# The per-channel weights of the first sampling layer: from one wide VectorE product to diagonal matmuls

## The edit

The nine channel-weight columns are made into nine diagonal matrices once (`wk`). TensorE turns the nine taps of a tile into three banks, ScalarE copies the 128 x 1152 turned samples to SBUF, and TensorE multiplies them by the diagonals and sums over taps. The copy and the products run two tiles behind, VectorE's addition three. `dw` is loaded as 128 x 9 with the first constants, not as 128 x 9 x 128 with the rest. The sample buffer is free again after the turn.

```diff
-                        act.wait_ge(s["out_mm"], i - SLOTS + 1)
+                        act.wait_ge(s["turned_mm"], i - SLOTS + 1)
...
-                for i in range(ALL_TILES):
-                    first_corner(i)
+                def take_turned(i):
+                    act.wait_ge(s["turned_mm"], i + 1)
+                    if i >= TSLOTS:
+                        act.wait_ge(s["out_mm"], i - TSLOTS + 1)
+                    nc.scalar.copy(turned[:, i % TSLOTS, :].rearrange("p (a n) -> p a n", a=3),
+                                   ps[:, 3 * (i % 2):3 * (i % 2) + 3, 0:CH]).then_inc(s["turned"], 1)
+
+                for i in range(ALL_TILES + 2):
+                    if i < ALL_TILES:
+                        first_corner(i)
+                    if i >= 2:
+                        take_turned(i - 2)
...
+                dve.wait_ge(g["first_loaded"], g["first_total"])
+                for k in range(K2):
+                    last = nc.vector.tensor_scalar(wk[:, k, :], g["ident"][:, :], g["dw"][:, k:k + 1], None,
+                                                   ALU.mult)
+                last.then_inc(s["diag"], 1)
...
-                def by_channel(i):
-
-                    dve.wait_ge(s["summed"], (i + 1) * GROUPS)
-                    at = samp[:, i % SLOTS, :, :]
-                    nc.vector.tensor_tensor(at, at, g["dw"][:, :, :], ALU.mult).then_inc(s["weighed"], 1)
...
-                for i in range(ALL_TILES):
-                    pe.wait_ge(s["weighed"], i + 1)
-                    if i >= OUTS:
-                        pe.wait_ge(s["added"], i - OUTS + 1)
+                pe.wait_ge(s["diag"], 1)
+                def turn(i):
+                    pe.wait_ge(s["summed"], (i + 1) * GROUPS)
+                    if i >= 2:
+                        pe.wait_ge(s["turned"], i - 1)
                     for k in range(K2):
-                        last = nc.tensor.matmul(ps[:, 4 + i % OUTS, 0:128], samp[:, i % SLOTS, k, :], g["ident"][:, :],
-                                                start=(k == 0), stop=(k == K2 - 1), is_transpose=True)
+                        last = nc.tensor.transpose(ps[:, 3 * (i % 2) + k // 3, (k % 3) * 128:(k % 3 + 1) * 128],
+                                                   samp[:, i % SLOTS, k, :], g["ident"][:, :])
+                    last.then_inc(s["turned_mm"], 1)
+
+                def combine(i):
+                    pe.wait_ge(s["turned"], i + 1)
+                    if i >= 2:
+                        pe.wait_ge(s["added"], i - 1)
+                    for k in range(K2):
+                        last = nc.tensor.matmul(ps[:, 6 + i % 2, 0:128], wk[:, k, :],
+                                                turned[:, i % TSLOTS, k * 128:(k + 1) * 128],
+                                                start=(k == 0), stop=(k == K2 - 1))
                     last.then_inc(s["out_mm"], 1)
+
+                for i in range(ALL_TILES + 2):
+                    if i >= 2:
+                        combine(i - 2)
+                    if i < ALL_TILES:
+                        turn(i)
```

More of the change, by code:

```diff
@@ L42 @@
 SLOTS = 3
-OUTS = 4
-LAG2 = 2
+TSLOTS = 2
+LAG2 = 3
 GROUPS = 3
@@ L194 @@
                          "gap gaps gather00 gather01 gather02 gather10 gather11 gather12 gather20 gather21 gather22 "
-                         "first_corner partial summed weighed out_mm added passed")
+                         "first_corner partial summed turned_mm turned out_mm added diag passed")
 def sampling_layer(nc, g):
@@ L218, in sampling_layer @@
         samp = sb("samp", [128, SLOTS, K2, 128])
-        zero = sb("zero", [GUARD, TWIDE])
+        turned = sb("turned", [128, TSLOTS, K2 * 128])
         wts, idx = g["wts2"], g["idx2"]
@@ L222, in sampling_layer @@
         corners = [g["corner2"][:, 0, :, :], g["corner2"][:, 1, :, :], third]
+        wk = sb("wk", [128, K2, 128])
         xg = sb("xg", [128, N])
         early = sb("early", [128, 1])
-        gap = zero[:, :]
+        gap = turned[0:GUARD, 0, 0:TWIDE]
         table = [nc.dram_tensor(f"table0_{b}", [TROWS, TWIDE], F32).ap() for b in range(B)]
@@ L380, in add @@
                     xt = g["x"][:, i * 128:(i + 1) * 128]
-                    ins = nc.vector.tensor_tensor(xt, ps[:, 4 + i % OUTS, 0:128], xt, ALU.add)
+                    ins = nc.vector.tensor_tensor(xt, ps[:, 6 + i % 2, 0:128], xt, ALU.add)
                     ins.then_inc(s["added"], 1)
@@ L391, in _ @@
                         sum_corners(i)
-                        if i == 0:
-                            dve.wait_ge(g["rest_loaded"], 16 * (len(CONSTS) - FIRST))
-                        by_channel(i)
                     if 0 <= i - LAG2 < ALL_TILES:
@@ L1867 @@
     ("ident", [128, 128]), ("gavg", [128, 128]), ("base", [128, TILES * 2 * K2]),
-    ("pw", [128, 128]), ("off_w", [128, 1, RO]), ("off_b", [OT * RO, 1]),
-    ("dw", [128, K2, 128]),
+    ("pw", [128, 128]), ("off_w", [128, 1, RO]), ("off_b", [OT * RO, 1]), ("dw", [128, K2]),
     ("w1", [128, RP]), ("b1", [RP, 1]), ("gamma", [RP, 1]), ("beta", [RP, 1]),
@@ L1874 @@
 ]
-FIRST = 6
+FIRST = 7
 def load_first(sp, g):
@@ L1958, in lay_out @@
         "off_b": thrice(i["L0_conv_off_b"]),
-        "dw": np.repeat(i["L0_conv_dw_w"].reshape(C, K2).T[None], 128, 0),
+        "dw": i["L0_conv_dw_w"].reshape(C, K2),
         "w1": rep(i["L1_conv_w1"]).T, "b1": rep(i["L1_conv_b1"]), "gamma": rep(i["L1_conv_gamma"]),
```

## What the kernel has to compute

```python
xp  = einsum('bchw,oc->bohw', gn(x), pw_w)
off = einsum('bchw,oc->bohw', xp, off_w) + off_b          # 9 taps, (dy, dx) each
y, xc = base_y + off_y, base_x + off_x
sampled = bilinear_gather(xp, y, xc)                      # four corners for each tap and position
out = einsum('bckhw,ck->bchw', sampled, dw_w.reshape(C, 9))
x = x + out
```

## Where the time went without the edit

| | |
|---|---|
| median of 3 runs | 2328.5 us |
| profiled execution, its span | 2329.12 us, 2327.2 us |
| the gathers' first start and last start | 34.17 us, 495.73 us |
| all gather starts (L244), GpSimd busy | 221.3 us in 216 and 109.0 us in 108 |
| the wide product (L376), VectorE busy | 48.9 us in 36, 1359 ns each |
| turn and sum (L451), TensorE busy | 78.5 us in 324 |
| copy of 384 turned samples in the third layer (L670), ScalarE | 476 ns each |
| VectorE, ScalarE, GpSimd, TensorE busy in 290 to 348 us | 46.90, 13.29, 42.68, 10.91 us |
| TensorE's granted clock there | 0.50 |

### Profiler output for the unedited kernel

The page is one execution under the profiler, slowest core; times in us unless marked ns, Lnnn a source line. Parts: engine busy times, 40 slices in busy tenths (PEclk is TensorE's granted clock), DMA queues, the critical chain, the costliest instruction groups (busy, mean ns, idle before and its releaser), DMA issues.

```text
span 2327.2 us, 35551 instructions
## 1 busy us (share of the span) xinstructions
PE 1729.4 (74%) x11884; PEld 913.3 (39%) x11884; DVE 1734.1 (75%) x4078; ACT 1198.7 (52%) x3229; POOL 1094.8 (47%) x1240
## 2 busy tenths in 40 slices
PE   4111111117998977876699999999999999999998
PEld 2111111113554456665444444444444444444443
DVE  5476776687999777762497777777788888888871
ACT  3222222211000154556447777777777777777776
POOL 4676777643666365645476766676513000000000
PEclk8555555556999978988879999999999999999999
DMA  8666666630000154446343433343202111010101
GB/s 264 178 184 181 185 183 185 181 108 5 1 1 1 46 150 136 145 130 204 76 114 97 109 89 92 98 112 87 60 7 34 22 23 26 17 31 14 26 2 41
DMA packets 90661, 212.13 MB, mean 91 GB/s; under 512 B 18416, under 2 KB 43632, under 8 KB 90352
## 3 DMA queue, kind: packets, MB, share of 16 engines
q0 software_dynamic: 51840, 169.91, 24.9%
q1 hardware_dynamic: 38640, 39.97, 7.7%
HBM read 175.21 MB, written 13.37 MB: 81 GB/s over the span
## 4 chain that ended last, share of the span: by engine, by line
PE 42%; ACT 4%; issue 2%; DVE 2%; POOL 1%; another core or an unknown queue 0%; DMA 0%; SPq 0%; ACTq 0%; POOLq 0%
PE ps L1715 13%; PE ps L1751 13%; PE ps L1729 11%; ACT l_e L1461 2%; PE ps L1808 2%; PE ps L1798 1%; PE ps L1736 1%; DVE l_mx L1585 1%; ACT corner L1432 1%; PE ps L1762 1%; PE ps L1768 0%; POOL corner L1319 0%; PE ps L1789 0%; POOL l_part L1329 0%
## 5 line engine op out<-in xcount | busy, mean ns | idle before, releaser
L1585 DVE TENSOR_REDUCE l_mx<-ps 128x1 f32<-128x384 f32 x1728 | 836.6, 550 | 169.0 <-PE ps L1729 157.0
L1461 ACT ACTIVATE l_e<-ps 128x384 f32<-128x384 f32 x1728 | 726.0, 512 | 256.3 <-PE ps L1715 241.7
L1715 PE MATMUL ps<-l_qs,l_ks 99*128 99x384 bf16 x1728 | 568.0, 332 | 30.6 <-ACT l_e L1461 24.2
L1729 PE MATMUL ps<-l_ka,l_qs 96*128 96x384 bf16 x1728 | 574.3, 335 | 14.9 <-DMA l_qs<-l_part 9.7
L739 DVE SCALAR_TENSOR_TENSOR m_prod<-ps,c_b,m_pad 128x384 f32<-128x384 f32 x588 | 325.4, 611 | 80.6 <-PE ps L939 52.7
L451 PE MATMUL ps<-c_ident,l_samp 128*128 128x128 f32 x324 | 78.5, 427 | 409.0 <-DVE l_samp L376 284.1
L1751 PE MATMUL ps<-l_e,l_v_s 128*32 128x384 f32 x3456 | 335.6, 497 | 1.6 <-ACT l_e L1461 0.8
L1715 PEld LDWEIGHTS ps<-l_qs,l_ks 99*128 99x128 bf16 x1728 | 166.3, 97 | 405.4 <-ACT l_e L1461 219.4
L1358 POOL CAST l_nsp<-l_nm 128x3 bf16<-128x3 f32 x96 | 18.3, 191 | 548.3 <-DVE l_nm L1590 499.2
L244 POOL DMA_INDIRECT corner<-table,idx x216 | 221.3, 1025 | 111.8 <-issue 63.9
L367 DVE SCALAR_TENSOR_TENSOR l_samp<-corner,wts,l_samp 128x128 f32<-128x128 f32 x648 | 185.4, 348 | 91.4 <-remote 73.7
(11 more groups left out here) (198 smaller groups left out, 1903.3 us busy)
## 6 DMA issues: line engine op xcount, KB each, us to landing
corner<-table,idx POOLq DMA_INDIRECT x540
l_ka<-l_part SPq DMA_DIRECT2D x96, 72.0 KB
l_ks<-l_part SPq DMA_DIRECT2D x96, 72.0 KB
table<-l_tok SPq DMA_DIRECT2D x8, 640.0 KB, 6.4
table<-m_red SPq DMA_DIRECT2D x8, 640.0 KB, 4.9
l_qs<-l_part SPq DMA_DIRECT2D x96, 48.0 KB
l_qs<-l_part SPq DMA_DIRECT2D x96, 24.0 KB
out<-x_map SPq DMA_DIRECT2D x12, 192.0 KB, 1.9
```

Of the source, the lines that this page charges most:

```text
L1461: nc.scalar.activation(e[:, w % 2, i, :], ps[:, st_bank(at), 0:QC], ACT.Exp).then_inc(s["st_free"], 1)
L1585: nc.vector.tensor_reduce(mx[:, ga % MAX_SLOTS, u // NQC, u % NQC:u % NQC + 1], ps[:, ab_bank(at), 0:CH], AX.X, ALU.max) \
L1715: nc.tensor.matmul(ps[:, bank, 0:QC], ks[:, head % 2, kt * 128:(kt + 1) * 128], qs[:, gb % 3, j * QC:(j + 1) * QC], start=True, stop=True) \
L1729: nc.tensor.matmul(ps[:, bank, 0:CH], qs[0:KROWS, ga // CT % 3, q0:q0 + 128], ka[:, head % 2, k0:k0 + CH], start=True, stop=True).then_inc ...
```

## A guess before measuring

GpSimd's gather starts and VectorE's sums were taken to share the sampling stage's limit. Last start 30 us earlier, backlog 8 to 12 us smaller, less some 4 us at the end: about 36 us gained, 2292 us, range 2270 to 2316.

## On the chip

The kernel needs nearly the same time, 0.5% more.

Measured over 42 timed runs of each, side by side, the kernel after takes 2336.97 us in the median (2325.91 to 2352.26) and the kernel before takes 2325.94 us (2311.75 to 2338.94): a ratio of 1.005, with a 95% interval of 1.0038 to 1.0062.

A forecast was written before the change was run, and what follows sets the result against it.

The forecast's parts named there:

- The first term: In the sampling stage, GpSimd's last gather start comes about 30 us earlier, from shorter starts and fewer waits on sums.
- the other two: At the sampling stage's end: backlog behind the last gather start shrinks about 8 to 12 us; the last tile costs some 4 us.
- 18 us of long gather starts: In the sampling stage, removing VectorE's wide product gives GpSimd back some 18 us of gather starts that ran long.
- 12 us of GpSimd's waits: In the sampling stage, GpSimd gets back 12 us of its waits on VectorE's sums.
- the work behind the last start: VectorE's backlog after the last gather start, 31 us, shrinks by two products and some pauses, about 8 to 12 us.
- The 4 us at the end of the last tile: The last tile pays some 4 us for a three-bank copy, three times 0.48 us, and nine more products at low clock.
- the nine diagonals are made where VectorE waits: Making the nine diagonals falls into time when VectorE waits; no separate cost was given.
- the 405 us: Time that 324 undisturbed gather starts on GpSimd need in the sampling stage, at 0.95 us plus 0.30 us each.
- 24 us of long starts and 37 us of waits: Split of the 57 us that GpSimd's gather starts took beyond their undisturbed need in the sampling stage.
- The sentence on the other side: VectorE's unexplained pauses grow with instructions added on TensorE and ScalarE; 45 us longer would give about 2340 us.
- A chance of 0.73 for faster: Chance given that the whole kernel gets faster by over 1%; 0.22 for within 1%, 0.05 for slower by over 1%.

## Afterwards

### Why the prediction was wrong

The forecast was 36 us less, with a range of 2270 to 2316 us; the time was 2337 us and the kernel 0.5% slower. The forecast was a sum of three terms: the last gather start comes 30 us earlier, the work left over behind it shrinks by 8 to 12 us, and the end of the last tile costs 4 us more. In the profiled executions the last gather start came 14.0 us later, the work behind it shrank by 7.9 us, and the end cost 3.3 us more: together 9.3 us more. The first term failed, and the other two held, the second within 0.1 us of its range.

**The main cause.** Taking the wide product off VectorE is worth nothing here. The kernel before with the product simply left out, and nothing in its place, took 1.0001 times the time of the kernel before (0.9965 to 1.0036). VectorE was idle for 129 us before its additions in this stage (its "pauses"); without the product it was idle for 186 us. The pauses aren't left-over time that shrinks with the work: they grow by nearly what is taken away. The half per cent that the change costs hangs on the diagonal products: with one of the nine a tile and all the rest of the change in place, the ratio was 1.0000 (0.9971 to 1.0030), with all nine it is 1.0050 (1.0038 to 1.0062). How the products are paid isn't shown. VectorE's waits before it can add to x are 19.4 us with nine, 3.0 us with one and 1.5 us before the change; but nine products added to the kernel before brought waits of 15.8 us with pauses 18.5 us shorter, and a ratio of 1.0033 (1.0000 to 1.0066).

**Point by point.**

- That the change would give back 18 us of long gather starts to GpSimd was right in size: the starts' busy time fell by 15.5 us, from 330.3 to 314.8, and the longest takes 1.16 us where one took 2.00.
- That it would give back 12 us of GpSimd's waits is the step that failed, and with it the last start 30 us earlier. GpSimd's waits for VectorE's sums and for unnamed releasers grew from 37 to 69 us, by twice what the shorter starts saved. The prediction treated starts and waits as separate prices that GpSimd pays, and both engines as the limit. But VectorE's additions waited for gathered data only once in the kernel before, for 1.2 us, so shorter starts had nothing to bring forward there. It is GpSimd that waits for VectorE: it may refill a buffer only when VectorE has summed it, and VectorE's sums come late through its pauses, which were 52.4 us longer in the kernel after and 57.0 us longer with the product left out alone.
- That the work behind the last start would shrink by two products and some of the pauses, 8 to 12 us, was right but for 0.1 us: from the last gather start to the end of the last sum 27.7 us passed before and 19.8 us after. There VectorE's pauses did get shorter (3.1 us to 0.5 us, added up from the traces); over the whole stage they grew.
- The 4 us at the end of the last tile were right: 3.67 us from the last sum to the last addition before, 6.95 us after, 3.3 us more. The copy that was estimated at three times 0.48 us took 1.12 us. The tail was the one place where the prediction looked for the products' price. Of the 17.9 us more that VectorE waits before its additions to x, the last two additions hold 4.2 (4.15 + 1.52 after, 1.48 before); the rest lies further ahead in the stage.
- That the nine diagonals are made where VectorE waits was nearly right: the first gather start came at 35.2 us where it was 34.2, and two runs of the kernel before, without diagonals (one with products added that nobody reads, one with halved gathers), had it at 35.0 and 35.1, so at most 1 us is theirs.
- GpSimd's starts took 57 us longer than the 405 us that they were said to need undisturbed, and the prediction split these into 24 us of long starts and 37 us of waits, which is 61: the 405 us are some 3 us too high by rounding. It moves nothing in the forecast.
- The sentence on the other side, pauses longer by 45 us and 2340 us in all, named what happened, within 8 us and 3 us. It gave the wrong reason, the instructions added on TensorE and ScalarE; the pauses grow as much with none added, so that it came close in the pauses is partly luck. A chance of 0.73 for faster was far too much for a sum of which half came from waits and pauses with no known cause.

**What the pauses are.** An addition needs the result of the one three instructions before it, so VectorE waits there on its own signal. Nearly all of the pauses sit at such places (127 of the 129 us before, 179 of the 182 us after, counted from the traces). They aren't waits for gathered data, of which VectorE's additions had one in the kernel before and two in the kernel after (releaser, us, times):

```profile
  ACT l_samp L314: 1.2, 1
```

```profile
  ACT l_samp L315: 2.5, 2
```

A stretch of the kernel before with such pauses, in which GpSimd starts gathers with hardly a break:

```profile
128.09 1.66 DVE L367 SCALAR_TENSOR_TENSOR l_samp<-l_corner,wts,l_samp 128x128 f32<-128x128 f32 x6 [1.95 <-remote]
128.58 0.94 POOL L244 DMA_INDIRECT corner<-table,idx  x1 [0.30 <-issue]
...
133.07 0.88 DVE L367 SCALAR_TENSOR_TENSOR l_samp<-l_corner,wts,l_samp 128x128 f32<-128x128 f32 x3 [3.32 <-issue]
...
140.85 0.94 POOL L244 DMA_INDIRECT l_corner<-table,idx  x1 [2.48 <-remote]
141.52 1.81 DVE L367 SCALAR_TENSOR_TENSOR l_samp<-l_corner,wts,l_samp 128x128 f32<-128x128 f32 x6 [3.96 <-remote]
```

The same in the kernel after:

```profile
125.07 0.88 DVE L383 SCALAR_TENSOR_TENSOR l_samp<-corner,wts,l_samp 128x128 f32<-128x128 f32 x3 [3.96 <-remote]
...
128.59 0.88 DVE L383 SCALAR_TENSOR_TENSOR l_samp<-corner,wts,l_samp 128x128 f32<-128x128 f32 x3 [2.64 <-remote]
...
136.33 0.37 PE L458 MATMUL ps<-c_ident,l_samp 128*128 128x128 f32 x1 [1.75 <-issue]
137.04 0.88 DVE L383 SCALAR_TENSOR_TENSOR l_samp<-l_corner,wts,l_samp 128x128 f32<-128x128 f32 x3 [6.40 <-remote]
```

Three or six additions, 0.88 or 1.7 us of work, are followed by 2 to 6 us of nothing, and TensorE too issues one matmul at a time with a gap of 1.75 us. In other stretches VectorE runs a tile's 27 additions in 7.91 us without a pause, although GpSimd starts gathers as closely. This is one of the kernel before:

```profile
320.83 7.91 DVE L367 SCALAR_TENSOR_TENSOR l_samp<-l_corner,wts,l_samp 128x128 f32<-128x128 f32 x27
321.64 0.95 POOL L244 DMA_INDIRECT corner<-table,idx  x1 [0.30 <-issue]
...
325.43 1.00 POOL L244 DMA_INDIRECT corner<-table,idx  x1 [0.30 <-issue]
326.73 1.00 POOL L244 DMA_INDIRECT corner<-table,idx  x1 [0.30 <-issue]
```

So an unbroken row of gather starts doesn't by itself bring the pauses. With the additions reordered, so that nine instructions and not three lie between an addition and the one it needs, the waits on VectorE's own signals vanished. But in its unbroken runs of 5.60 us one gather start a tile was held for 3.4 to 5.5 us, and the kernel was 1.6% slower than before the change.

**What stays open.** Why VectorE's signals are late in some stretches, and why they are late for longer when its work is taken away, isn't settled. It isn't the gathered bytes: with half of them the pauses were 124 and 183 us and the ratios the same. It isn't work on TensorE: the pauses are as long with one product a tile, or with none, as with nine. Nor does slowing VectorE help: five more instructions a tile that nobody reads, 86 us in all, shortened the pauses by 69 us in the kernel without the product and by 48 us in the kernel after, and made neither faster. No run took the gather starts themselves away.

### What to carry to other kernels

An engine's idle time with no named releaser is not slack that shrinks when its work does: leave the work out altogether in one run before moving it, since that run bounds what the move can gain, and here it would have shown a gain of zero. In this ring of two engines, where one refills the buffers that the other has summed, VectorE's time was exchanged for its own waits almost one for one when the product and the wait before it, 62 us, went, and for some three quarters when 86 us of work were added; so add up the whole idle time of both engines, not the long instructions alone. Work moved to an engine that is mostly idle can still have a price: with eight of the nine products a tile left out, the half per cent was gone. Look at the waits of the result's reader first, at the end of the stage above all.

### What was not expected of the hardware

- A gather start on GpSimd can be held while VectorE's instructions run unbroken. One that began under the wide product of 1.36 us took 2.00 us and ended 0.82 us after it; with the additions reordered, one under 21 additions in a row of 5.60 us took 3.37 us and ended 0.83 us after them, against 0.95 us under additions that wait for each other. But two other starts under the same 21 additions took 0.95 and 0.98 us. The Trainium skill's page "SBUF — State Buffer" says in its section "Who interferes with whom" that "A DVE instruction with two SBUF inputs contends with a GpSimd instruction that reads SBUF". Both of these VectorE instructions have two tensor inputs in SBUF, and the kernel keeps the gathers' indices there. The held starts agree with it if a start reads its indices through SBUF while it runs, which no run shows; the starts that weren't held show that it doesn't tell the whole.
- VectorE's own signals, which elsewhere in the same stage let a tile's 27 additions pass in 7.91 us without a pause, came 2 to 6 us late in some stretches, and half the gathered bytes (93 GB/s in place of 182) changed nothing in it.
- TensorE's granted clock was 0.50, the 1.2 GHz level, in the 58 us from 290 us before the change, with 10.91 us busy. After the change it was 0.68 on average in the same stretch, a mixture of its two levels (1.2 and 2.4 GHz), with 25.27 us busy. The turns went from 427 to 389 ns each over the stage, and the matmuls of the products took 359 ns each. With one product a tile, where the clock was 0.50 in that stretch, they took 423 ns and the turns 427.
